# Layer-norm statistics of the last stage: channel halves added on GpSimd, one matmul each for mean and mean square

## The diff under test

For each chunk GpSimd adds the two channel halves of `x2` into `std` (free until the square root writes it), and the two halves of the squares into the first half of `sq`. The mean and the mean square are then one matmul each, on the sum. GpSimd gets a loop over the chunks and two new semaphores; TensorE's waits move to them.

```diff
+        x2_summed = sem("x2_summed")
+        sq_summed = sem("sq_summed")
...
+            def sums(n, k):
+
+                pool.wait_ge(x2_ready, n + 2)
+                pool.wait_ge(rstd_done, n)
+                nc.gpsimd.tensor_tensor(std[:], x2[:, k, 0], x2[:, k, 1], ALU.add).then_inc(x2_summed, 1)
+                pool.wait_ge(squared, n + 1)
+                nc.gpsimd.tensor_tensor(sq[:, 0], sq[:, 0], sq[:, 1], ALU.add).then_inc(sq_summed, 1)
+
+            with pool.Fori(0, B * CHUNKS // 2) as j:
+                for k in range(2):
+                    sums(2 * j + k, k)
...
-            def mean(n, k):
-
-                pe.wait_ge(x2_ready, n + 2)
-                for kt in range(KT):
-                    last = nc.tensor.matmul(pj[0][:], mean_w[:], x2[:, k, kt], start=kt == 0, stop=kt == KT - 1)
-                last.then_inc(mean_done, 1)
+            def mean(n):
+
+                pe.wait_ge(x2_summed, n + 1)
+                nc.tensor.matmul(pj[0][:], mean_w[:], std[:], start=True, stop=True).then_inc(mean_done, 1)

             def variance(n):
-                pe.wait_ge(squared, n + 1)
-                for kt in range(KT):
-                    last = nc.tensor.matmul(pj[1][:], mean_w[:], sq[:, kt], start=kt == 0, stop=kt == KT - 1)
-                last.then_inc(var_done, 1)
+                pe.wait_ge(sq_summed, n + 1)
+                nc.tensor.matmul(pj[1][:], mean_w[:], sq[:, 0], start=True, stop=True).then_inc(var_done, 1)
```

More of the change, by code:

```diff
@@ L1413, in chunk @@
                         if ft == 3:
-                            mean(n + 1, 1 - k)
+                            mean(n + 1)
                         if ft == 5:
@@ L1424, in _ @@
             project(0)
-            mean(0, 0)
+            mean(0)
             variance(0)
```

## The program it belongs to

```python
xf = shortcut + xr                      # xr: (attention + gaze) @ proj_w.T + proj_b
h = _ln(xf, norm2_g, norm2_b)
h = gelu(h @ fc1_w.T + fc1_b, approximate=False) @ fc2_w.T + fc2_b
xf = xf + h

def _ln(x, g, b):
    m = x.mean(-1, keepdims=True)
    v = ((x - m) ** 2).mean(-1, keepdims=True)
    return (x - m) / jnp.sqrt(v + EPS) * g + b
```

## Where the time went without the edit

| | us |
|---|---|
| median of 3 runs | 3443.88 (3443.71 to 3445.82) |
| profiled execution, its own time | 3439.56 |
| span of the profiled execution | 3437.8 |
| TensorE matmuls busy, whole span | 3290.3 (96%) |
| VectorE busy | 2265.0 (66%) |
| ScalarE busy | 1731.6 (50%) |
| GpSimd busy | 2147.9 (62%) |

### One profiled run, no edit

How to read it: one execution, slowest core, us unless ns; L and a number is a source line. 1 busy time by engine, 2 the same in 40 slices (tenths; PEclk the granted TensorE clock), 3 DMA queues, 4 the chain that set the end, 5 groups by cost and what they waited for, 6 DMA issues and landing times. The chain is left out here.

```text
span 3437.8 us, 94097 instructions
## 1 busy us (share of the span) xinstructions
PE 3290.3 (96%) x35520; PEld 2035.6 (59%) x35520; DVE 2265.0 (66%) x2934; ACT 1731.6 (50%) x2998; POOL 2147.9 (62%) x2377
## 2 busy tenths in 40 slices
PE   7999999999999899999999999969997988999999
PEld 4566666666666556666666666635555985444444
DVE  6788888788886578878878888647775444222221
ACT  7455555555555745555555555536664521233322
POOL 6799999999999679999999999943333000000000
PEclk9999999999999999999999999989998999999999
DMA  2000000000000100000000000032221770101010
GB/s 73 1 14 6 6 6 12 6 6 12 6 7 14 45 2 8 12 6 6 12 6 6 12 6 6 14 84 81 73 73 55 200 216 19 37 24 37 24 37 19
DMA packets 71865, 110.98 MB, mean 32 GB/s; under 512 B 6592, under 2 KB 41920, under 8 KB 71744
## 3 DMA queue, kind: packets, MB, share of 16 engines
q1 hardware_dynamic: 66272, 100.26, 9.8%
q10 hardware_dynamic: 5472, 9.13, 0.8%
HBM read 75.81 MB, written 25.17 MB: 29 GB/s over the span
## 5 line engine op out<-in xcount | busy, mean ns | idle before, releaser
L433 POOL TENSOR_TENSOR p_low<-probs 128x384 bf16<-128x384 f32 x2048 | 1871.5, 937 | 191.5 <-ACT probs L343 105.0
L343 ACT ACTIVATE probs<-sT 128x512 f32<-128x512 f32 x2048 | 1112.0, 595 | 899.4 <-PE sT L200 898.7
L490 DVE TENSOR_REDUCE chunk_max<-s_max 128x1 f32<-128x1024 f32 x960 | 1174.6, 1224 | 387.5 <-PE s_max L190 381.6
L213 PE MATMUL acc<-g_sb,probs 128*128 128x129 bf16 x8192 | 861.7, 221 | 5.0 <-POOL p_low L433 4.4
L215 PE MATMUL acc<-g_sb,p_low 128*128 128x65 bf16 x8192 | 832.4, 193 | 0.0
L213 PEld LDWEIGHTS acc<-g_sb,probs 128*128 128x128 bf16 x8192 | 738.9, 98 | 132.0 <-POOL p_low L433 13.3
L215 PEld LDWEIGHTS acc<-g_sb,p_low 128*128 128x128 bf16 x8192 | 728.6, 98 | 120.3 <-issue 0.5
L199 PE MATMUL sT<-q,kh 128*128 (+1 forms) x2048 | 779.2, 380 | 0.0
L200 PE MATMUL sT<-q,kl 128*128 (+1 forms) x2048 | 777.5, 380 | 0.0
L190 PE MATMUL s_max<-kh,q 128*128 128x512 bf16 x1920 | 574.9, 381 | 6.7 <-DVE chunk_max L490 6.7
L496 DVE TENSOR_TENSOR p_low<-probs 128x256 bf16<-128x256 f32 x1024 | 512.9, 501 | 61.9 <-ACT probs L343 61.7
(11 more groups left out here) (108 smaller groups left out, 2719.8 us busy)
## 6 DMA issues: line engine op xcount, KB each, us to landing
band<-in_taps SPq DMA_DIRECT2D x128, 225.0 KB
x_ring<-in_x SPq DMA_DIRECT2D x16, 512.0 KB, 3.7
x_res<-in_x SPq DMA_DIRECT2D x32, 256.0 KB, 2.8
x_scratch<-y SPq DMA_DIRECT2D x32, 256.0 KB, 2.2
window_x_in<-x_scratch SPq DMA_DIRECT2D x16, 512.0 KB, 3.7
v_sb<-window_vt SPq DMA_DIRECT2D x256, 32.0 KB
o_scratch<-window_o_sb ACTq DMA_DIRECT2D x16, 512.0 KB, 3.3
osum<-o_scratch SPq DMA_DIRECT2D x4, 2048.0 KB, 15.3
```

The lines of the kernel that those rows point to most:

```text
L213: nc.tensor.matmul(out, p_high[:, u % 4, cols], g_sb[:, 2 * u + k, :], start=u == 0 and k == 0 and t % 2 == 0, stop=False, skip_group_chec ...
L343: nc.scalar.activation(probs[:, u % 4, k * GROUP:(k + 1) * GROUP], sT[:, SCORE_BANK[j]], ACT.Exp).then_inc(exped, 1)
L433: last = nc.gpsimd.tensor_tensor(p_low[:, u % 4, cols], probs[:, u % 4, cols], p_high[:, u % 4, cols], ALU.subtract)
L490: nc.vector.tensor_reduce(chunk_max[:, p:p + 1], s_max[:].rearrange("p h n -> p (h n)"), X, ALU.max).then_inc(pair_free, 1)
```

## Timing with the edit

The edit saved 0.69% of the run time.

The changed kernel took 3419.93 us (median of 4 runs, 3418.39 to 3422.02) against 3443.8 us for the kernel before (4 runs, 3437.48 to 3445.82). The ratio is 0.9931, 95% interval 0.9917 to 0.9945: 23.9 us faster, and between 18.9 and 28.6 us by the interval. The profiled execution of the changed kernel took 3420.38 us.

What follows compares the result with a forecast made beforehand. The prediction took TensorE's gapless matmuls to bound the last stage: 25.7 us saved in 15 chunks, less 0.7 us lost at chunk 0, made 25 us, so 3419 us, range 3414 to 3426.

Steps and rivals of the forecast that it cites:

- two matmuls, 1.71 us, for each of 15 chunks: Last stage, TensorE's gapless stream: one matmul less in mean and variance each, 15 x 1.71 = 25.7 us saved.
- the additions would fit beside the stream: Two GpSimd additions per chunk end before their matmuls, within 3.45 us (mean) and 4.29 us (variance), over 2 us to spare.
- The price: One 128x512 fp32 addition on GpSimd, taken as 1.04 us from a two-input fp32 operation of that shape.
- the shorter variance: In the stream, it takes at most 0.86 us from the 4.6 us the next chunk's input is ready early.
- the additions meet no work of VectorE: At mean and variance VectorE waits for TensorE, so GpSimd's additions run beside no VectorE work; no time charged.
- the loss at chunk 0: Ahead of the stream, in series: two additions for two matmuls, 2 x (1.04 - 0.86) plus handovers, about 0.7 us lost.
- The way to slower: Additions of say 5.5 us make TensorE wait in every chunk: 24 us lost, about 3468 us; chance of slower 0.02.

## Looking back

### Why the prediction was right

The main cause is that TensorE issues its matmuls without a gap while it makes the statistics of 15 of the 16 chunks, so each matmul taken out shortens the kernel by its own time. From the point where this stream runs at an even pace (behind the first eight records of the MLP's first step, fc1) to the end, the kernel before took 544.17 us and the changed one 518.33: 25.84 us less, which is 30 matmuls of 0.86 us. The forecast had two matmuls, 1.71 us, for each of 15 chunks: 25.7 us. With only the mean's matmul taken out the same part took 531.25 us, 12.92 less, exactly half; with one matmul each on unsummed halves and no additions at all it took 518.44, against 518.33 with them.

That the additions would fit beside the stream was right. Making them without using them, all matmuls kept, left that part at 544.11 us, and making each twice in the changed kernel left it at 518.39. The forecast gave an addition 3.45 us between its input and the mean's matmul, and 4.29 before the variance's, and priced it at 1.04 us. It took 1.27 us, about a fifth more, and still ended 2.09 and 2.95 us early. The price was read from a row that is no addition: line 755 subtracts from each group of 64 elements one value that they share. A multiplication with such a shared input took as long (1043 ns, line 761), and an addition of two full fp32 inputs of 128x256, in an earlier stage of the kernel before, took 637 ns (line 444). Twice that, an estimate of 1.27 us, would have been the nearer price; whether the shared input makes the difference, no run isolates. The Trainium skill, "GPSIMD Engine Reference", section 3.1, gives 4497 ns for an fp32 addition of 2048 elements; a quarter of it, an estimate of 1124 ns for 512, lies between 1042 and 1265, and the measured 1265 ns decides.

The forecast held that the shorter variance would take at most 0.86 us from the 4.6 us by which the next chunk's input is ready before TensorE reads it: the lead of 4.58 us became 3.72. It held too that the additions meet no work of VectorE. No VectorE instruction ran during any of the 32 additions, and its subtraction stayed at 685 ns; what the two engines would cost each other side by side, this case doesn't show.

The term that was mis-sized is the loss at chunk 0, whose statistics run ahead of the stream with nothing to hide behind. It was forecast at 0.7 us: two additions of 1.04 in place of two matmuls of 0.86, plus handovers. The profiled executions show 1.99. Of these, 0.98 us lie ahead of the first fc1 matmul. TensorE's waits for mean and variance grew by 1.34 us each (1.56 to 2.90 and 2.55 to 3.89), an addition and a handover of 0.07. The variance's matmuls fell from 3.66 to 2.07 us, but the mean's did not fall (1.98 to 2.08): its two had run at a granted clock of 1.00, and the single one that remains ran at 0.50. The projection took 0.20 less. The other 1.01 us lie in the first eight fc1 records, which took 5.07 us at a granted clock of 0.69 before and 6.08 at 0.57 after; for the clock the forecast had no term. The clock differs from one execution to the next, so not all of the 1.99 can be laid on the change. The stage's sum is 25.84 - 1.99 = 23.85 us, and the medians differ by 23.87. That the two agree so closely is luck: the interval of that difference is 18.9 to 28.6 us.

The way to slower, additions so long that TensorE waits for them in every chunk, would have needed more than the doubled additions: with each made twice the kernel took 3421.74 us in all, and the mean's second sum still came 0.76 us early.

### What to carry to other kernels

Where one engine issues without a gap and others idle beside it, work taken from it is worth its full issue time, read from start to start in the timeline and not from the length of one record (0.43 against 0.59 us here). What replaces that work is free so long as it ends before the slot of the instruction that reads it; compare its length with that slack, not with the work saved. Take its price from a row with the same operation and the same kind of inputs. Count the places outside the steady stream separately: there the same replacement is in series.

### What the runs showed of the hardware

TensorE's granted clock at the start of the stage moves more time from one execution to another than the change loses there. Chunk 0's projection is the same code, with the same code ahead of it, in all six kernels profiled. In all six TensorE's matmuls ran at a granted clock of 1.00 until 1.87 us before it. Its eight records then took 3.67 us at 1.00 (2.4 GHz) in two kernels, 5.37 at a mean of 0.68 in one, and 6.53 to 6.75 at 0.54 to 0.56, nearly all at 1.2 GHz, in three. The Trainium skill, "TensorE: Matmul & The Clock Gate", section "What's actually happening", says of the start of a kernel that how many matmuls run at the low clock varies from run to run; here it varies in the middle of one, though each of the six executions is of another kernel.

The first fc1 records come after a longer idle time. The windows of the changed kernel show them (us of the stretch; busy time of PE, PEld, DVE, ACT and POOL; then the granted clock, DMA share and GB/s):

```profile
2894.10:2900.10 6.00, 6.00 (x8) 2.56 (x9) 0.00 (x0) 1.97 (x2) 0.00 (x0) 0.57 0.00 0
2900.20:2916.00 15.80, 15.80 (x38) 7.00 (x37) 2.69 (x4) 3.70 (x5) 2.53 (x2) 1.00 0.00 1
```

After 7.04 us without a matmul the first eight fc1 records ran at a mean granted clock of 0.57, mostly at 1.2 GHz, and took 6.08 us; the records behind them ran at 1.00, that is 2.4 GHz. Over the six kernels, after the same idle time, these eight records took 4.99 to 6.55 us. The two kernels that keep all matmuls of mean and variance had 5.07 and 4.99 us, the four with one or two taken out 5.78 to 6.55. That points to the removed matmuls rather than to the waits for additions, but with one execution of each it is not shown, and whether the change itself slows them stays open.

The stages ahead of the change, the same code in all six, ended 2865.03 to 2871.93 us into the span. That spread of 6.9 us is over three times the loss at chunk 0. Most of it is there before the windowed attention, whose first matmuls began at 2292.5 to 2298.9 us; its cause stays open.
